# Latent attention in an eight-layer kernel: full-shape matmuls, a fused scale, mask and maximum, and four buffers for the output weights

**Trace summary.** The page is one execution under the profiler, slowest core; times in us unless marked ns, Lnnn a source line. Parts: engine busy times, 40 slices in busy tenths (PEclk is TensorE's granted clock), DMA queues, the critical chain, the costliest instruction groups (busy, mean ns, idle before and its releaser), DMA issues. The chain is left out here.

```text
span 2667.3 us, 37374 instructions
## 1 busy us (share of the span) xinstructions
PE 2276.0 (85%) x13232; PEld 1649.9 (62%) x13232; DVE 1506.6 (56%) x3187; ACT 1169.6 (44%) x3027; POOL 948.2 (36%) x720
## 2 busy tenths in 40 slices
PE   6899999999977967775558857679999998899998
PEld 5787878788756842232446634466666664677776
DVE  3344444444453279998666464368889897522223
ACT  3565566556655256664530033135555555311112
POOL 4434333523203226665010010124444443455553
PEclk8999999999998979989668877689999999899999
DMA  2101010100004000000010001400000000222221
GB/s 83 40 17 40 25 40 17 40 25 19 14 14 151 1 5 1 1 0 7 1 64 2 3 18 68 173 18 1 1 1 1 1 1 1 98 95 83 93 85 56
DMA packets 20333, 93.65 MB, mean 35 GB/s; under 512 B 3314, under 2 KB 4338, under 8 KB 15778
## 3 DMA queue, kind: packets, MB, share of 16 engines
q1 hardware_dynamic: 20148, 91.26, 9.8%
HBM read 89.15 MB, written 2.10 MB: 34 GB/s over the span
## 5 line engine op out<-in xcount | busy, mean ns | idle before, releaser
L741 DVE TENSOR_TENSOR gqa_out_t_lo<-bank,gqa_out_t_hi 128x256 fp32r<-128x256 f32 x128 | 54.3, 425 | 306.7 <-ACT gqa_out_t_hi L643 306.7
L1114 PE MATMUL bank<-ssm_read_out,ident 128*128 128x512 f32 x256 | 153.0, 690 | 66.9 <-POOL ssm_read_out L1212 56.3
L1212 POOL TENSOR_TENSOR ssm_read_out<-ssm_state,ssm_c_row 128x512 f32<-128x512 f32 x128 | 167.3, 1307 | 94.0 <-DVE ssm_state L1313 89.8
L2307 POOL TENSOR_TENSOR mla_queries_t<-mla_queries_t,mla_rotated 64x256 f32<-64x256 f32 x128 | 92.7, 724 | 248.1 <-DVE mla_rotated L2351 248.1
L2467 POOL TENSOR_TENSOR moe_w_lo<-moe_weights,moe_w_hi 128x1536 fp32r<-128x1536 f32 x40 | 139.9, 3497 | 104.9 <-DVE moe_w_hi L2601 104.9
L629 ACT ACTIVATE gqa_scores<-gqa_scores,gqa_denominators 128x128 f32<-128x128 f32 (+1 forms) x256 | 102.7, 448 | 147.9 <-DVE gqa_denominators L733 147.9
L259 PE MATMUL bank<-ident,norm_normed 128*128 128x128 f32 x256 | 56.0, 402 | 121.6 <-ACT norm_normed L234 121.4
L1313 DVE TENSOR_TENSOR_SCAN ssm_state<-ssm_decay,bank 128x512 f32<-128x512 f32 x128 | 155.3, 1214 | 2.2 <-ACT ssm_decay L1196 1.6
L400 POOL TENSOR_TENSOR gqa_q_sq<-gqa_q_t 128x512 f32<-128x512 f32 x64 | 66.7, 1043 | 249.0 <-ACT gqa_q_t L598 246.3
L2274 ACT ACTIVATE mla_probs_t<-bank 128x384 f32<-128x384 f32 x128 | 62.8, 490 | 190.1 <-PE bank L2201 190.0
L2222 PE MATMUL bank<-mla_w_value_out,mla_out_t 128*128 128x512 f32 x256 | 143.5, 644 | 0.0
(11 more groups left out here) (393 smaller groups left out, 6993.2 us busy)
## 6 DMA issues: line engine op xcount, KB each, us to landing
moe_weights<-in_w SPq DMA_DIRECT2D x40, 768.0 KB, 4.2
gqa_weights<-in_Wqkv SPq DMA_DIRECT2D x8, 1536.0 KB, 6.5
gqa_weights<-in_Wo SPq DMA_DIRECT2D x8, 1024.0 KB, 4.9
mla_w_out<-in_w_out SPq DMA_DIRECT2D x8, 1024.0 KB, 7.0
mix_w_qkv<-in_Wqkv SPq DMA_DIRECT2D x3, 1024.0 KB, 5.0
mla_w_q_up_t<-in_w_q_up_nope_t SPq DMA_DIRECT2D x2, 1536.0 KB, 8.3
ffn_down_int<-in_down SPq DMA_DIRECT2D x11, 256.0 KB, 2.7
ffn_gate_int<-in_gate SPq DMA_DIRECT2D x4, 688.0 KB, 5.9
```

The costliest lines, as they stand in the source:

```text
L1114: nc.tensor.matmul(bank[Y + i][:], ident[:], hc[:, u % READS, :], start=(n == 0), stop=(n == STATES - 1)).then_inc(S["y_mm"], 1)
L1212: nc.gpsimd.tensor_tensor(hc[:, u % READS, :], hs[:, u % SCANS, :], c_row[:, (u // 2) % CS, :], ALU.mult).then_inc(S["read"], 1)
L2307: nc.gpsimd.tensor_tensor(out, out, rot[L:P, i % 2, :], ALU.add).then_inc(S["q_add"], 1)
```

**Starting point.**

| | before |
|---|---|
| time, median of 3 (us) | 2670.51 (2664.26 to 2672.71) |
| profiled execution: its own time, its span (us) | 2669.05, 2667.3 |
| granted TensorE clock, mean over the span | 0.925 |
| granted clock in each 50 us stretch from 1800 to 2250 us (inside the loop) | 1.00 |
| TensorE, VectorE, ScalarE, GpSimd busy in 2100 to 2150 us | 50.0, 44.2, 26.6, 21.4 us of 50 |
| granted clock in 1650 to 1700 and 1700 to 1750 us (block of the weights) | 0.59, 0.73 |
| data moved in these two stretches | 172, 165 GB/s |
| VectorE busy for one unit, its eight instructions added up | 3.36 us |

**Task.**

```python
H, QL, KVL, DN, DR, DV = 32, 192, 64, 128, 64, 128      # heads, latents, head sizes
c_q = hidden_states @ w_q_down                           # 192 wide
q_nope = (c_q @ w_q_up_nope).reshape(b, s, H, DN).transpose(0, 2, 1, 3)
q_rope = (c_q @ w_q_up_rope).reshape(b, s, H, DR).transpose(0, 2, 1, 3)
c_kv = hidden_states @ w_kv_down                         # 64 wide
k_rope = (hidden_states @ w_k_rope)[:, None]
...
q_lat = jnp.einsum('bhsd,hdr->bhsr', q_nope, wuk)
scores = jnp.einsum('bhsr,btr->bhst', q_lat, c_kv) + jnp.einsum('bhsd,btd->bhst', q_rope, k_rope[:, 0])
scores = scores / jnp.sqrt(jnp.float32(DN + DR))
scores = jnp.where(causal, scores, jnp.finfo(scores.dtype).min)
probs = jax.nn.softmax(scores, axis=-1)
out_lat = jnp.einsum('bhst,btr->bhsr', probs, c_kv)
out = jnp.einsum('bhsr,hdr->bhsd', out_lat, wuv)
out = out.transpose(0, 2, 1, 3).reshape(b, s, H * DV)
return out @ w_out
```

**Modification.**

- The last matmul of the query projection contracts 128 rows instead of 64; the added rows of its moving operand are zeros, written once.
- The value matmuls use a latent tile that holds each 64-column block twice, so they write all 128 rows of the bank; the copy out still takes one half.
- Scale, mask and maximum: one scalar_tensor_tensor of 384 columns and two tensor_reduce become two tensor_tensor_reduce of 128 and 256 columns, which write the negated scores and their minimum; the exponential takes a scale of -1.
- The output weights use four buffers instead of two; the two new ones lie in the branch tile. The loads of the rope weights come later in the order of issue.

```diff
--- before.py
+++ after.py
@@ -1995,10 +1995,17 @@
             uv = sb("w_uv", [P, H, L])
-            HS = 4
+            HS, AHEAD = 4, 4
             wout = sb("w_out", [P, 2, HS, C])
+
+            def out_weights(c):
+
+                if c % AHEAD < 2:
+                    return wout[:, c % AHEAD]
+                return branch[:, HS * (c % AHEAD - 2):HS * (c % AHEAD - 1), :]
...
@@ -2010,18 +2017,18 @@
                 sp.dma_start(uv[:], d["w_uv6"]).then_inc(S["uv"], 16)
                 for c in range(H // HS):
-                    if c == 2:
+                    if c == 4:
                         sp.wait_ge(S["a_mm"], H // 8)
                         sp.wait_ge(S["b_mm"], H // 8)
                         sp.dma_start(uk[:], d["w_q_up_rope_low6"]).then_inc(S["rope"], 16)
-                    if c == 4:
+                    if c == 6:
                         sp.wait_ge(S["rope_lo"], 1)
...
-                    if c >= 2:
-                        sp.wait_ge(S["vo_mm"], HS * (c - 1) // 2)
-                    sp.dma_start(wout[:, c % 2], d["w_out6"][:, c * HS:(c + 1) * HS]).then_inc(
-                        S[f"out{c % 2}"], 16)
+                    if c >= AHEAD:
+                        sp.wait_ge(S["vo_mm"], HS * (c - AHEAD + 1) // 2)
+                    sp.dma_start(out_weights(c), d["w_out6"][:, c * HS:(c + 1) * HS]).then_inc(
+                        S[f"out{c % AHEAD}"], 16)
...
@@ -2111,8 +2118,8 @@
-            cq2_lo = sb("query_latent_2_lo", [QL2, TOKENS], FP32R)
-            ckv = sb("latent", [P, NT, L])
+            cq2_lo = sb("query_latent_2_lo", [P, TOKENS], FP32R)
+            ckv = sb("latent_twice", [P, NT, 2, L])
...
@@ -2172,11 +2179,12 @@
                             pe.wait_ge(S["c_lo"], 2 * NH2)
+                            pe.wait_ge(S["no_low"], 1)
...
                         nc.tensor.matmul(b, wq2[:, h, :], cq2_hi[:, tok], start=False, stop=False)
-                        ins = nc.tensor.matmul(b, wq2[0:QL2, h, :], cq2_lo[:, tok], start=False, stop=True)
+                        ins = nc.tensor.matmul(b, wq2[:, h, :], cq2_lo[:, tok], start=False, stop=True)
...
@@ -2184,7 +2192,7 @@
                     if u >= 2:
-                        pe.wait_ge(S["biased"], u - 1)
+                        pe.wait_ge(S["maxed"], u - 1)
...
@@ -2206,10 +2214,9 @@
-                    r = slice(L * (h % 2), L * (h % 2 + 1))
                     o = bank[5]
-                    nc.tensor.matmul(o[r, 0:SEQ], ckv[:, 2 * bt, :], pt[:, u % 2, 0:SEQ], start=True, stop=False)
-                    nc.tensor.matmul(o[r, P:SEQ], ckv[:, 2 * bt + 1, :], pt[:, u % 2, SEQ:W], start=False,
+                    nc.tensor.matmul(o[:, 0:SEQ], ckv[:, 2 * bt], pt[:, u % 2, 0:SEQ], start=True, stop=False)
+                    nc.tensor.matmul(o[:, P:SEQ], ckv[:, 2 * bt + 1], pt[:, u % 2, SEQ:W], start=False,
                                      stop=True).then_inc(S["pv"], 1)
...
@@ -2263,7 +2270,7 @@
                         ins = nc.scalar.activation(sc[:, u % RING, lo:hi], sc[:, u % RING, lo:hi], ACT.Exp,
-                                                   bias=nmax[:, u % RING, i:i + 1],
+                                                   bias=nmax[:, u % RING, i:i + 1], scale=-1.0,
                                                    accum_out=den[:, u % RING, i:i + 1])
...
@@ -2285,8 +2292,9 @@
-                nc.scalar.activation(ckv[:].rearrange("p t l -> p (t l)"), bank[7][:], ACT.Copy).then_inc(
-                    S["kv"], 1)
+                for twice in range(2):
+                    nc.scalar.activation(ckv[:, :, twice, :], bank[7][:].rearrange("p (t l) -> p t l", l=L),
+                                         ACT.Copy).then_inc(S["kv"], 1)
...
@@ -2313,6 +2321,7 @@
+                nc.gpsimd.memset(cq2_lo[QL2:P, :].bitcast(FP32), 0.0).then_inc(S["no_low"], 1)
...
@@ -2356,12 +2365,10 @@
-                    nc.vector.scalar_tensor_tensor(out=s, in0=bank[2 + u % 2][:, 0:W], scalar=SCALE, in1=mask[:],
-                                                   op0=ALU.mult, op1=ALU.add).then_inc(S["biased"], 1)
-                    dve.wait_ge(S["biased"], u + 1)
                     for i, (lo, hi) in enumerate(((0, P), (P, W))):
-                        ins = nc.vector.tensor_reduce(nmax[:, u % RING, i:i + 1], s[:, lo:hi], AX, ALU.max,
-                                                      negate=True)
+                        ins = nc.vector.tensor_tensor_reduce(
+                            s[:, lo:hi], bank[2 + u % 2][:, lo:hi], mask[:, lo:hi], -SCALE, 3.0e38, ALU.add,
+                            ALU.min, accum_out=nmax[:, u % RING, i:i + 1])
                     ins.then_inc(S["maxed"], 1)
```

More of the change, by code:

```diff
@@ L1997, in latent_attention @@
             uv = sb("w_uv", [P, H, L])
-            HS = 4
+            HS, AHEAD = 4, 4
             wout = sb("w_out", [P, 2, HS, C])
+            def out_weights(c):
+                if c % AHEAD < 2:
+                    return wout[:, c % AHEAD]
+                return branch[:, HS * (c % AHEAD - 2):HS * (c % AHEAD - 1), :]
             S = {n: chip.layer_sem(keep, "mlw_" + n) for n in (
-                "uv", "rope", "rope_hi", "rope_lo", "out0", "out1", "a_mm", "b_mm", "a_hi", "a_lo",
+                "uv", "rope", "rope_hi", "rope_lo", "out0", "out1", "out2", "out3", "a_mm", "b_mm", "a_hi", "a_lo",
                 "b_hi", "b_lo", "vo_mm", "vo")}
@@ L2048, in _ @@
                     if j % (HS // 2) == 0:
-                        pe.wait_ge(S[f"out{c % 2}"], 16 * (c // 2 + 1))
+                        pe.wait_ge(S[f"out{c % AHEAD}"], 16 * (c // AHEAD + 1))
                     if j >= 2:
@@ L2054, in _ @@
                         ins = nc.tensor.matmul(bank[4 + j % 2][L * e:L * (e + 1), :], uv[:, h, :],
-                                               wout[:, c % 2, h % HS, :], start=True, stop=True)
+                                               out_weights(c)[:, h % HS, :], start=True, stop=True)
                     ins.then_inc(S["vo_mm"], 1)
@@ L2125, in latent_attention @@
             S = {n: chip.layer_sem(keep, "mla_" + n) for n in (
-                "wd", "wd_split", "tab", "c_mm", "c_hi", "c_lo", "kv_mm", "kv", "q_mm", "rot",
+                "wd", "wd_split", "no_low", "tab", "c_mm", "c_hi", "c_lo", "kv_mm", "kv", "q_mm", "rot",
                 "q_rot", "q_add", "s_mm",
-                "biased", "maxed", "exped", "rden", "scaled", "scaled_1st", "p_tr",
+                "maxed", "exped", "rden", "scaled", "scaled_1st", "p_tr",
                 "p_copied", "pv", "o_copied", "y_mm", "y")}
@@ L2231, in _ @@
                 ins.then_inc(S["kv_mm"], 1)
-                pe.wait_ge(S["kv"], 1)
+                pe.wait_ge(S["kv"], 2)
                 for u in range(UNITS + BEHIND + 3):
@@ L2334, in _ @@
                     dve.wait_ge(S["c_hi"], i + 1)
-                    nc.vector.tensor_tensor((cq2_lo if part else cq1_lo)[:, tok], bank[5 + i % 2][0:rows, :],
+                    nc.vector.tensor_tensor((cq2_lo if part else cq1_lo)[0:rows, tok], bank[5 + i % 2][0:rows, :],
                                             (cq2_hi if part else cq1_hi)[0:rows, tok].bitcast(FP32),
```

**After the run.** The kernel now needs 3.4% less time.

| | before | after |
|---|---|---|
| time, median (us) | 2667.39 (4 runs) | 2574.84 (2567.58 to 2577.68, 4 runs) |
| ratio, after to before | | 0.9656, 95% interval 0.964 to 0.9671 |
| span of the profiled execution (us) | 2667.3 | 2575.9 |
| one steady turn of the loop (us) | 3.77 | 3.09 |
| from the first score matmul L2190 of the loop to the last, 127 turns (us) | 475.8 | 394.0 |

(L2190 of before is L2198 after.) The two stretches give 81.8 + 9.9 = 91.7 us, against 91.4 us between the spans. The rest nearly cancels: the first value-output product starts 3.5 us later in the run after, and what follows the last score matmul is 3.2 us shorter. The later start is no work of the change: in the eight traces of this document this product starts anywhere from 1690.2 to 1698.7 us, behind layers that no run changes.

A forecast was written before the change was run, and what follows sets the result against it. The prediction took TensorE to limit the loop, with VectorE nearly as tight after the change. From 2670 us it took off 79 and 7 and added 1, giving 2585 us, range 2550 to 2632 us.

The forecast's parts named there:

- the loop: Attention loop: a turn falls from 3.77 to 3.15 us, 0.62 x 128 = 79 us saved.
- the output weights: Weight block: PE waited 15.8 us for output weights; loads that start ahead save 7 us.
- the zeroing and the second copy: Zeroing and the second latent copy: about 1 us added to the kernel.
- the size of one excursion: 64-row query matmul in the loop: entering and leaving its shape costs 0.20 + 0.15 us a turn.
- this half of the main term: Value matmuls, the turn's other odd shape: the same 0.35 us a turn, estimated from the 64-row matmul.
- TensorE's own need: Loop turn: if all the shape cost goes, PE needs 3.07 us.
- the step that was mis-sized: VectorE in the loop: needs 2.8 to 3.0 us plus gaps of 0.1 to 0.2, roughly tying with PE; turn 3.15 us.
- The way to slower: Denser loop drops TensorE's granted clock to 0.78: turn 3.94 us, kernel about 2686 us; chance of slower 0.03.
- a fused instruction at half rate: VectorE's fused pair takes about 1.4 us, cutting the gain to about 2650 us, 3.67 us a turn; no separate chance.

**Why the prediction was right: TensorE lost time at every change of shape in the loop, and VectorE had to be made quick enough too.**

The kernel went from 2667.39 to 2574.84 us, ratio 0.9656 (0.964 to 0.9671). The prediction was 2585 us with a range of 2550 to 2632. It took 79 us for the loop, 7 for the output weights and 1 us lost for the zeroing and the second copy; the traces show 81.8, 9.9 and 0.1 us (from the next block's first matmul to the first scores, 25.2 us before and 25.3 after). It started from 2670 us for the kernel before, which took 2667.39.

**The main cause.** The attention loop has 128 turns, one for each of 4 sequences x 32 heads. In each turn TensorE left its full 128 x 128 shape twice, once for a matmul that contracts 64 rows and once for a pair with 64 weight columns. Each excursion cost 0.34 us on top of the matmuls' own time: 0.19 us into the 64-row matmul and 0.15 out of it, 0.14 into the pair and 0.20 out. With both gone and zeros or a second copy in the unused half, the turn fell from 3.77 to 3.09 us, and the loop from 475.8 to 394.0 us from first to last scores. With the 64 rows alone put back the kernel took 2609.49 us (turn 3.43), with the 64 columns alone put back 2611.75 us (turn 3.42).

**It is the switch and not the narrow matmul.** With the 64-row matmul issued twice in a row, the second one added 0.12 us, what a full one adds, and the turn went from 3.43 to 3.55 us. The weight load of the one narrow matmul starts together with it (both at 2050.99 in the trace before), while at full shape, and for the second narrow one, it starts 0.11 us ahead (2002.15 against 2002.26 after the change). For the columns no run lengthened the pair, but within it the second matmul adds 0.21 us at either shape, so there too only the way in and out costs. In the trace before, which names the shapes 64*128 and 128*64, the load starts together with its matmul at all four changes of shape (2050.99, 2051.30, 2051.78 and 2052.57), and a switch there and back takes 0.34 us; what the engine does in this time no run shows.

**The prediction read the size of one excursion and guessed the other.** It took 0.35 us for the 64 rows from the matmul ends (measured 0.34), and supposed the same for the 64 columns, for which it showed no row. That held (0.34 us), so this half of the main term was a guess that came true, though the trace of the kernel before already held the ends to read it from. TensorE's own need of 3.07 us a turn was right (measured 3.09).

**VectorE: the step that was mis-sized.** The prediction had VectorE, at 2.8 to 3.0 us and up to 0.2 of gaps, nearly tie with TensorE and took 3.15 us a turn for it. The fused pair takes 0.64 us from first start to last end where the old chain had 1.25 us of busy time, VectorE still waits 0.16 us a turn, which leaves it 2.93 us with its gaps, and the steady turn is 3.09 us, all TensorE's. So that its 0.62 us x 128 = 79 us came near the measured 81.8 us is partly luck: a steady turn gives 0.68 us, which is 86.4 us over 127 turns, and 4.6 us of that are missing, 2.5 at the three boundaries between sequences and about 2 in the first and last turns, which do not hold every matmul. The sum had all turns alike.

**The boundaries.** There VectorE also copies two finished result tiles, one in each of two turns, and takes statistics of the tile copied before. Timeline after, around one boundary, chosen lines:

```profile
1976.69 0.68 DVE L91 BATCH_NORM_STATS2 branch_sums<-branch 128x6 f32<-128x512 f32 x1
1977.41 0.18 DVE L94 BATCH_NORM_AGGREGATE branch_mean_var<-branch_sums 128x2 f32<-128x6 f32 x1
1977.62 0.69 DVE L2389 COPY branch<-bank 128x512 f32<-128x512 f32 x1
...
1978.90 0.40 ACT L2272 ACTIVATE mla_scores<-mla_scores,mla_neg_max 128x128 f32<-128x128 f32 x1 [1.69 <-DVE mla_neg_max L2369]
...
1980.52 0.36 ACT L2289 ACTIVATE mla_out_t<-bank 64x256 f32<-64x256 f32 x1
...
1981.03 0.67 PE L2218 MATMUL bank<-mla_probs_t,mla_latent_twice 128*128 128x256 f32 x2 [0.86 <-ACT mla_out_t L2289]
```

The extra 0.68 + 0.18 + 0.69 = 1.55 us delay the minimum, the exponential that waits 1.69 us for it (0.5 us in the turns beside it), ScalarE's copy out behind it, and at last TensorE, which stands idle for 0.86 us. Two turns took 3.54 and 4.19 us instead of 3.09 here and at the next boundary; at the first, with no statistics yet for the first tile, one took 3.82 us. Over three boundaries that is 3.8 us; before the change it was 1.3 us, and with either narrow shape put back 0.6 to 0.7 us. That VectorE's extra work is the cause is read from the chain of waits in the trace; no run took the copies away. This loss, which goes again once TensorE is slower, is 3.1 to 3.3 us of what was missing when one narrow shape was put back: the 127 turns rose by 37 to 38 us where 0.34 us a turn would be 43 us (and 45 us had been expected). The rest lies in the first and last turns.

**The fused instruction alone is worth nearly nothing, and without it much of the gain is lost.** In the kernel before, with the fused instruction alone, the time was 2662.01 us (ratio 0.9988, 0.9977 to 0.9998): what VectorE saved turned into waiting for scores, 0.71 us a turn instead of 0.26. With all matmuls at full shape and VectorE's old chain the time was 2630.18 us, the average turn 3.47 us, and TensorE had idle time. From first to last scores: 475.8 us before, 472.3 with the fusion alone, 446.8 with the full shapes and the old chain, 394.0 with both. So 3.5 and 29.0 us apart, 81.8 us together.

**The output weights.** The prediction took 7 us for the two further buffers; the stretch from the first value-output product (w_uv times w_out) to the next block's first matmul shrank from 45.6 to 35.7 us, and with two buffers put back it was 44.4 us and the kernel 2583.23 us. So the term was 1 to 3 us too small. The waits for the weights fell from 15.8 to 8.8 us, just the 7 us; what the prediction left out is the clock. TensorE's own matmuls in this stretch took 21.2 us at a granted clock of 0.72 before and 18.2 us at 0.83 after, and with two buffers put back 20.6 us at 0.73. What keeps the rest was named correctly: the last two pieces are queued behind the rope weights, which wait for GpSimd's split, and TensorE waits 7.95 us for them.

**The rivals.** The way to slower was a denser loop that loses clock, put at a granted 0.78, a value that the author supposed; the granted clock was 1.00 in every 50 us stretch of the loop from 1800 to 2150 us, at 3.09 us a turn. The other was a fused instruction at half rate, estimated at 1.4 us a pair; the pair took 0.64 us.

**What to carry to other kernels.**

Read a matmul's cost in the profile from end to end, and compare it with a neighbour of the same size: here the excess on both sides of an odd shape was the switch, 0.19 and 0.15 us around the 64 rows, 0.14 and 0.20 us around the 64 columns. If a loop goes in and out of a 64-row or 64-column shape each turn, fill the operand with zeros or a copy, which saved 0.34 us a turn for each here, or keep the matmuls of one odd shape together: of two 64-row ones in a row the first added 0.31 us and the second 0.12, and the first full one after them 0.26 where it adds 0.11 otherwise. Before taking time from the limiting engine, add up the next one: here it stood at about 3.5 us against 3.77, and the matmul change alone stopped there, at 3.47 us a turn. Look for extra work of that next engine, such as tile copies at a batch boundary: the three boundaries cost 1.3 us before and 3.8 us after, where VectorE waited only 0.16 us a turn.

**What was not expected of the hardware.**

- Narrow weight columns cost as much as narrow contraction: 0.34 us for each excursion, although the one excursion is two float32 matmuls (each x2 in the trace) and the other one fp32r matmul (x1).
- A full-shape matmul with half of its rows zero adds 0.12 us where the 64-row one added 0.31 us; nothing was paid for the added rows.
- In the block of the weights TensorE's granted clock was 0.72, 0.73 and 0.76 in the three traces with two buffers and 0.78 to 0.83 in the five with four, in which it waited less for weights (8.8 to 10.0 us against 13.8 to 17.6). No run takes apart what raised the clock.
- The fused scale, add and minimum runs at 291 and 420 ns for 128 and 256 columns, which is about what the plain reductions that it replaces took (286 and 408 ns); its two accumulator reads of 83 ns overlap the instructions.
- With VectorE as the limit, turns of 3.33 and 3.61 us alternate in a steady pattern. Why two lengths take turns was not looked into.
